# Rebuilding the opening of a gated graph network kernel: split first load, idle-time transposes, moved weight turns

**Trace summary.** The page is one execution under the profiler, slowest core; times in us unless marked ns, Lnnn a source line. Parts: engine busy times, 40 slices in busy tenths (PEclk is TensorE's granted clock), DMA queues, the critical chain, the costliest instruction groups (busy, mean ns, idle before and its releaser), DMA issues.

```text
span 964.9 us, 11929 instructions
## 1 busy us (share of the span) xinstructions
PE 951.7 (99%) x4085; PEld 765.7 (79%) x4085; DVE 705.2 (73%) x1224; ACT 492.1 (51%) x812; POOL 30.5 (3%) x42
## 2 busy tenths in 40 slices
PE   6999999999999999999999999999999999999997
PEld 5888888888888888888888888888888888888886
DVE  6677877678677787767877678766887578866765
ACT  4654456444555456444554455444554455455543
POOL 3000000000000000000000010000000000000000
PEclk9999999999999999999999999999999999999999
DMA  5221342213322233232332323323233222331112
GB/s 218 88 88 44 110 153 87 87 56 116 132 87 87 71 125 109 87 109 74 100 129 72 123 69 102 132 71 107 87 109 130 73 79 87 130 123 52 44 44 87
DMA packets 53378, 93.53 MB, mean 97 GB/s; under 512 B 5866, under 2 KB 38132, under 8 KB 53236
## 3 DMA queue, kind: packets, MB, share of 16 engines
q1 hardware_dynamic: 53344, 93.35, 28.7%
q10 hardware_dynamic: 20, 0.01, 0.0%
HBM read 44.05 MB, written 40.89 MB: 88 GB/s over the span
## 4 chain that ended last, share of the span: by engine, by line
PE 97%; DVE 1%; issue 1%; POOL 0%; ACT 0%; DMA 0%; POOLq 0%; DVEq 0%
PE bank L338 97%; DVE adjT_lo L597 0%; DVE hn_lo L601 0%; PE bank L352 0%; DVE h_last L683 0%; DVE cand L680 0%; DVE stats L606 0%; POOL w_rows L318 0%; DVE hf_lo L601 0%; POOL rstd L314 0%; PE bank L390 0%; DVE h_first L618 0%; DMA x_in<-in_x 0%; ACT cand L577 0%; DVE x_out L673 0%
## 5 line engine op out<-in xcount | busy, mean ns | idle before, releaser
L724 DVE TENSOR_TENSOR rh<-r_buf,hf 128x512 f32<-128x512 f32 x96 | 66.2, 690 | 142.6 <-ACT r_buf L552 141.8
L338 PE MATMUL bank<-adjT_hi,hn_hi 128*128 128x512 f32 x384 | 152.4, 397 | 0.3 <-DVE adjT_lo L597 0.3
L338 PE MATMUL bank<-adjT_lo,hn_hi 128*128 128x512 f32 x384 | 152.1, 396 | 0.0
L338 PE MATMUL bank<-adjT_hi,hn_lo 128*128 128x512 f32 x384 | 152.1, 396 | 0.0
L577 ACT ACTIVATE cand<-bank,gate_bias 128x512 f32<-128x512 f32 x96 | 66.1, 689 | 114.4 <-PE bank L338 114.4
L492 ACT ACTIVATE a_hi<-bank 128x512 fp32r<-128x512 f32 x96 | 57.0, 594 | 118.7 <-PE bank L338 118.7
L597 DVE TENSOR_TENSOR a_lo<-bank,a_hi 128x512 fp32r<-128x512 f32 x96 | 65.7, 685 | 54.8 <-ACT a_hi L492 54.8
L552 ACT ACTIVATE r_buf<-bank,gate_bias 128x512 f32<-128x512 f32 x96 | 66.2, 690 | 72.6 <-PE bank L338 72.6
L492 ACT ACTIVATE u_kept<-bank 128x512 f32<-128x512 f32 x96 | 57.4, 598 | 77.6 <-PE bank L338 77.6
L680 DVE TENSOR_TENSOR cand<-z_buf,cand 128x512 f32<-128x512 f32 x96 | 64.4, 671 | 35.6 <-ACT cand L577 34.1
L338 PEld LDWEIGHTS bank<-adjT_hi,hn_hi 128*128 128x128 f32 x384 | 72.3, 188 | 18.2 <-issue 0.5
(11 more groups left out here) (85 smaller groups left out, 1851.0 us busy)
## 6 DMA issues: line engine op xcount, KB each, us to landing
h_bounce<-h_blocks SPq DMA_DIRECT2D x47, 512.0 KB, 2.6
h_nodes<-h_bounce SPq DMA_DIRECT2D x188, 128.0 KB, 3.0
x_in<-in_x SPq DMA_DIRECT2D x16, 512.0 KB, 4.5
x_out<-x_in SPq DMA_DIRECT2D x16, 512.0 KB, 2.9
f_bounce<-f_blocks SPq DMA_DIRECT2D x15, 512.0 KB, 2.6
f_feats<-f_bounce SPq DMA_DIRECT2D x60, 128.0 KB, 3.1
out<-x_out SPq DMA_DIRECT2D x14, 512.0 KB, 2.8
w_rows<-in_L_gnn_w_w SPq DMA_DIRECT2D x3, 512.0 KB, 8.4
```

The costliest lines, as they stand in the source:

```text
L338: last = pe.matmul(dst[:, :], w, m, start=start and i == 0, stop=stop and i == len(passes) - 1, skip_group_check=onto)
L724: dve.tensor_tensor(rh[:, c, :], r_buf[:, c, :], hf[s][:, c, :], ALU.mult).then_inc(rh_ready, 1)
```

**Timings so far.**

| what | value |
|---|---|
| time, median of 3 runs (lowest to highest) | 966.39 us (966.38 to 966.45) |
| the profiled execution: its own time, its span | 966.73 us, 964.9 us |
| PE busy | 951.7 us (99%) |
| DVE, ACT, POOL busy | 705.2 us, 492.1 us, 30.5 us |
| PE busy between 60 and 950 us | 890.00 us of 890.00 us |
| first work on PE (adjacency has landed) | 7.10 us |
| distance between the first load issues of SyncE (0.73, 1.20, 1.67 us) | 0.47 us |
| four turns of u5 on PE, from 26.26 us | 0.60 us |
| PE busy in the last 15 us (950 to 965) | 9.46 us |

**Task.**

```python
h = relu(layernorm(x))                        # x: (16, 512, 256)
for _ in range(3):
    a  = einsum('nm,bmd->bnd', adj, h)        # a_in and a_out are the same: in_mat = out_mat = adj
    av = concatenate([a, a], -1)
    z  = sigmoid(av @ w3_w.T + w3_b + h @ u3_w.T + u3_b)
    r  = sigmoid(av @ w4_w.T + w4_b + h @ u3_w.T + u3_b)
    hv = tanh(av @ w5_w.T + w5_b + (r * h) @ u5_w.T + u5_b)
    h  = (1 - z) * h + z * hv
out = x + h
```

**Change tried.** The first x goes in four loads, one of each quarter m, ahead of the adjacency. PE runs 28 transposes of the identity before the adjacency is turned. The adjacency is turned into banks 4 to 7 instead of 2 to 5, and u3 into bank 3 ahead of the aggregation. w4 is turned between the two halves of the aggregation as before, w3 and w5 after the u3 product instead of ahead of it, and the preparation of w5 and u5 moves in the queues of ACT and DVE: w5 takes the place that u5 had, u5 goes behind rh_hi and rh_lo. POOL starts on the halves of the weights when the first graph is split (`first_lo`) instead of when it is normalised. The second graph's `take_first` goes behind the sigmoid of z on ACT and behind `keep` on DVE, in slot 0 of every pair.

```diff
--- before.py
+++ after.py
...
         x_loaded = [sem(f"x_loaded{s}") for s in range(SETS)]
+        x0_loaded = [sem(f"x0_loaded{m}") for m in range(M)]
         out_stored = [sem(f"out_stored{s}") for s in range(SETS)]
...
         PREP = [("adj", m) for m in range(M)] + [(n, 0) for n in ("u3", "w4", "w3", "w5", "u5")]
-        PREP_BANK = [2, 3, 4, 5, 6, 7, 6, 7, 6]
-        EARLY = M + 2
+        PREP_BANK = [4, 5, 6, 7, 3, 6, 7, 6, 7]
+        WARMING = 28
         SUMMED = ["w4", "w3", "w5"]
...
                 slot(PAIRS - 1, j, False, True)
+        def loads(p, s):
+
+            return p + s
+
         def hop_count(p, j):
...
             def keep_x(p, s):
-                sp.wait_ge(x_loaded[s], 16 * (p + 1))
+                sp.wait_ge(x_loaded[s], 16 * loads(p, s))
                 sp.dma_start(x_out[s][:, :, :], x_in[s][:, :, :]).then_inc(x_copied[s], 16)
...
                     store_and_refill(p, 0)
-            load_x(0, 0)
+            for m in range(M):
+                sp.dma_start(x_in[0][:, m, :], x_v[0, 0][:, m, :]).then_inc(x0_loaded[m], 16)
             sp.dma_start(adj_rows[:, :, :], adj.rearrange("(q k) n -> q k n", k=M)).then_inc(adj_loaded, 16)
...
             load_weight("u5", u5_w)
-            for s in range(SETS):
-                keep_x(0, s)
+            for m in range(M):
+                sp.wait_ge(x0_loaded[m], 16)
+            sp.dma_start(x_out[0][:, :, :], x_in[0][:, :, :]).then_inc(x_copied[0], 16)
+            keep_x(0, 1)
             pairs(sp, slot)
...
             inverse_deviation(0, 0)
-            pool.wait_ge(normed, 2)
+            pool.wait_ge(first_lo, 2)
             sum_halves("w4")
             sum_halves("w3")
+            sum_halves("w5")
             inverse_deviation(0, 1)
-            sum_halves("w5")
             with pool.Fori(0, PAIRS - 1) as p:
...
                         pe.wait_ge(w_loaded[name], 16)
-                    if i >= EARLY:
+                    if i > M:
                         pe.wait_ge(prep_hi, i - 1)
...
                         if first:
-                            pe.wait_ge(prep_hi, max(m, c) + 1)
-                            pe.wait_ge(prep_lo, max(m, c) + 1)
+                            pe.wait_ge(prep_hi, m + 1 if c == 0 else M + 1)
+                            pe.wait_ge(prep_lo, m + 1 if c == 0 else M + 1)
                         done = products(agg_z[c], [(hn_hi[s][:, m, cols], hn_lo[s][:, m, cols],
...
                     if first and c == 0:
-                        for i in range(M, EARLY):
-                            prepare(i)
+                        prepare(M + 1)
             def hidden_part(p, j, first):
...
                 if first:
-                    for i in range(EARLY, EARLY + 2):
-                        prepare(i)
                     pe.wait_ge(bias_loaded, 16 * len(BIASES))
...
                 hidden_part(p, j, first)
+                if first:
+                    prepare(M + 2)
                 pe.wait_ge(a_hi_ready, unit(p, j))
...
                 if first:
-                    pe.wait_ge(prep_hi, EARLY)
-                    pe.wait_ge(prep_lo, EARLY)
+                    prepare(M + 3)
                 for c in range(C):
...
                 if first:
-                    prepare(len(PREP) - 1)
-                    pe.wait_ge(prep_hi, EARLY + 1)
-                    pe.wait_ge(prep_lo, EARLY + 1)
+                    prepare(M + 4)
+                    pe.wait_ge(prep_hi, M + 3)
+                    pe.wait_ge(prep_lo, M + 3)
                 for c in range(C):
...
             pe.wait_ge(ident_ready, 1)
+            for _ in range(WARMING):
+                pe.transpose(turned[0][:, 0:P], ident[:, :], ident[:, :])
             for m in range(M):
...
             turn_first()
+            prepare(M)
             pairs(pe, slot)
...
                 if first:
-                    for i in range(EARLY, EARLY + 2):
-                        prepare(i)
                     act.wait_ge(bias_turned, 1)
...
                 if first:
+                    prepare(M + 2)
                     act.wait_ge(bias_ready, 3)
...
                 if first:
-                    prepare(len(PREP) - 1)
+                    prepare(M + 3)
                 for c in range(C):
...
                 if first:
+                    prepare(M + 4)
                     split_first(0, 1)
-                if j == 0:
-                    take_first(p, 1)
                 if j == UNITS - 1 and not last:
...
                                    bias=gate_bias[:, 1, c:c + 1]).then_inc(z_ready, 1)
+                if j == 0:
+                    take_first(p, 1)
                 if not last and j >= UNITS - SETS:
...
             split_first(0, 0)
-            for m in range(M):
-                prepare(m)
+            for i in range(M + 1):
+                prepare(i)
             take_first_turned()
-            for i in range(M, EARLY):
-                prepare(i)
+            prepare(M + 1)
             pairs(act, slot)
...
                 return dve.scalar_tensor_tensor(out=dst, in0=src, scalar=0.0, in1=f32(hi), op0=ALU.max, op1=ALU.subtract)
-            def statistics(p, s):
-                dve.wait_ge(x_loaded[s], (p + 1) * 16)
+            def statistics(p, s, first=False):
+                if not first:
+                    dve.wait_ge(x_loaded[s], 16 * loads(p, s))
                 for m in range(M):
+                    if first:
+                        dve.wait_ge(x0_loaded[m], 16)
                     last = dve.bn_stats(stats[:, m, :], x_in[s][:, m, :])
...
                 if first:
-                    for i in range(EARLY, EARLY + 2):
-                        prepare(i)
                     dve.wait_ge(bias_copied, 1)
...
                                           ALU.add).then_inc(bias_ready, 1)
+                    prepare(M + 2)
                     normalise(0, 1)
...
                 if first:
-                    prepare(len(PREP) - 1)
+                    prepare(M + 3)
                 for c in range(C):
...
                     low(rh_lo[:, c, :], rh[:, c, :], rh_hi[:, c, :]).then_inc(rh_lo_ready, 1)
+                if first:
+                    prepare(M + 4)
                 for c in range(C):
...
                     split_first(0, 1)
-                if j == 0:
-                    take_first(p, 1)
-                    if not first:
-                        add_x(p - 1, 1)
+                if j == 0 and not first:
+                    add_x(p - 1, 1)
                 if j == UNITS - 1:
...
                                              op0=ALU.subtract, op1=ALU.mult).then_inc(keep_ready, 1)
+                if j == 0:
+                    take_first(p, 1)
                 if not last and j >= UNITS - SETS:
                     split_first(p + 1, s)
-            statistics(0, 0)
+            statistics(0, 0, first=True)
             normalise(0, 0)
             split_first(0, 0)
-            for m in range(M):
-                prepare(m)
+            for i in range(M + 1):
+                prepare(i)
             take_first_turned()
+            prepare(M + 1)
             statistics(0, 1)
-            for i in range(M, EARLY):
-                prepare(i)
             pairs(dve, slot)
```

**Effect.** The kernel needs nearly the same time, 0.49% more.

The changed kernel took 971.54 us (median of 6 runs, 968.11 to 972.06) against 966.42 us for the kernel before (6 runs, 966.16 to 966.72): a ratio of 1.0049, 95% interval 1.0038 to 1.0059. It is slower by 5.1 us. The profiled execution took 971.82 us, its span is 969.9 us, 5.0 us above the span before.

A forecast was written before the change was run, and what follows sets the result against it. PE was taken to bound the kernel, so only its first 35 us count: 966.4 us less 2.1 gained at the start plus 2.1 waiting for u5, stated as 966.2 us, range 964.8 to 967.8 us.

The forecast's parts named there:

- a gain of about 2.1 us before the end of the w4 product: In the opening: faster adjacency turns, an earlier aggregation and no wait for the sums end the w4 product about 2.1 us earlier.
- the sum: Whole kernel: 966.4 - 2.1 + 2.1 = 966.4 us, stated as 966.2 us because the opening gain may be somewhat larger.
- The new wait for u5, about 2.1 us: Before the w5 product: PE waits for u5's low part, ready at 31.56 us where w3 ends at about 29.5 us.
- Three more loads delay the adjacency by about 0.6 us: At the opening: three more loads ahead of the adjacency delay it about 0.6 us, estimated from 0.47 us between issues.
- The identity turns bring PE to speed and the adjacency's turns take about 1.9 us: At the opening: identity transposes speed PE up, so the 16 adjacency turns take about 1.9 us instead of 3.66 us.
- the way to the other side: At the opening: PE slows again before the adjacency, turns keep 3.66 us, about 968.5 us; slower by over 0.2%: chance 0.13.
- A wait costs its length: At the w5 product: the wait for u5 was counted as about 2.1 us, with no further loss behind it.
- The start of the aggregation at 11.0 us instead of 12.28: At the opening: aggregation starts at about 11.0 us, behind the u3 turn, once PE finishes its turns rather than DVE its queue.
- The steady slots do not change: After the opening: ACT and DVE have slack in the steady slots, so the moved `take_first` costs nothing there.

**Why the prediction was wrong.**

The prediction was 966.2 us with a range of 964.8 to 967.8 us: a gain of about 2.1 us before the end of the w4 product, eaten by a new wait of 2.1 us for u5. Measured were 971.54 us, slower by 5.1 us, interval 1.0038 to 1.0059.

The main cause is that PE rests twice in the rebuilt opening and that each rest can be followed by a stretch at half clock of about 3.4 us. In the profiled run PE stood 2.85 us for the adjacency and then turned it at a granted clock of 0.50 (3.54 us instead of about 2.1), and stood 2.04 us for u5 and then ran the w5 product at 0.50 (4.42 us instead of 2.80). With x in one load and u5 prepared right after w5 both rests go, the clock stays at 1.00, and the kernel takes 965.02 us: 6.5 us less than the full change and 1.4 us less than before. Either edit alone takes away 3.5 us (one load, 968.03 us) or 4.1 us (early u5, 967.40 us) of the measured median.

On the prediction's own scale: the w4 product was to end 2.1 us earlier and the wait for u5 to eat that. It ended 1.35 us later. With x in one load it did end 2.19 us earlier (24.07 against 26.26 us), the w5 product then started at 29.50 us as before, and the four of ten runs in which the clock stayed up took 966.46 to 966.64 us. So the sum was good for a kernel whose adjacency lands as before and whose clock does not fall.

- **The new wait for u5, about 2.1 us: right.** It was read from the queues of ACT and DVE, where u5 went behind `rh_hi` and `rh_lo`. It measured 2.04 us in each of the five profiles that keep this order and leave PE idle there, whatever went on before it.
- **Three more loads delay the adjacency by about 0.6 us: the step that failed first.** It was an estimate from the 0.47 us between load issues, as if the transfers behind them kept their pace. Three such distances are already 1.4 us, and the issue of the adjacency's load did move by that much, from 1.20 to 2.60 us. The adjacency landed at 10.04 us instead of 7.10 in the profiled run, at 8.88 us in the changed kernel's lowest run. The four loads alone, put into the kernel before, made it land at 8.47 us, with times over 2.6 us; in 4 KB instead of 1 KB runs it landed at 7.90 us, with times within 0.6 us. The first packets of the adjacency took 0.8 to 1.0 us in the median behind the small runs, 0.31 us behind one load, and the last ones straggled. The identity turns are not what delays it: without them it landed at 9.79 us.
- **The identity turns bring PE to speed and the adjacency's turns take about 1.9 us: the mechanism was right, its condition was not met.** With x in one load they took 2.10 us right behind the identity turns. In the change a rest of 2.85 us lay between, and they took 3.54 us; with 54 identity turns instead of 28, and so no rest, they took 2.10 us at nearly the same start. The prediction had named the loss of this gain as the way to the other side, at 968.5 us, and gave slower than before by over 0.2% only 0.13.
- **A wait costs its length: the second step that failed.** The prediction counted 2.1 us for u5 and nothing behind it, and gave no reason for that. In the profiled run the wait brought another 1.6 us, since the clock fell 0.75 us after PE went on and the w5 product ran into it. This is not in every execution: with one load, four of ten runs took about 966.5 us and five about 968.6 us. Of the five profiles with this wait of 2.04 us three have the fall behind it.
- **The start of the aggregation at 11.0 us instead of 12.28: wrong by the landing and the clock.** It was 14.65 us. With one load it was 11.12 us, but that near hit is partly luck: the estimate held 0.6 us for a later landing, which is not there with one load, and PE waited 0.56 us for DVE's `adjT_lo`, which was no longer to be what PE waits for.
- **The steady slots do not change: right.** From the first u5 matmul (5.16 us late) to the end of the span (5.0 us late) nothing more was lost or won, and no cost of the moved `take_first` shows beside the wait for u5; it was never tried by itself, nor were the moved banks and weight turns. Once that wait is gone, PE stands 0.4 to 0.5 us for `a_lo` in the second slot, which the prediction did not see.

The rows tell only in part when the clock falls. It fell to 0.50 at 9.9 us, 2.7 us into the rest for the adjacency, in the changed kernel's first profile, and at 10.9 us, after a rest of 2.00 us, with u5 prepared early. In another profile of the changed kernel it stayed at 1.00 through a rest of 1.74 us and one of 2.04 us. Apart from the last microseconds of the span, no profile here has a fall without a rest of at least 2.0 us ahead of it; why such a rest brings it in one execution and not in the next is open.

On turns the Trainium skill's page "TensorE: Matmul & The Clock Gate", section "Part 4: PE-mode transpose", says that transposes do not bring the full clock (its figures there are for bf16, the turns here are f32). The traces here do not agree: from rest to 6.5 us PE ran nothing but identity turns, the weight loads of these turns fell from 231 to 141 ns, and the first clock record, at 6.48 us, reads 1.00. By that sentence the identity turns would be worth nothing anywhere; with one load the adjacency's turns behind them took 2.10 us instead of 3.66.

**What to carry to other kernels.**

A wait that is put on the busy engine of a tight stretch is to be priced with what its clock does afterwards: here 2.04 us of waiting cost up to 3.6 us. Warm-up work (here turns of an identity, to raise the clock) helps only if it lasts until the real work arrives, so take out what makes the landing late, or give it a margin over the latest landing and count what the margin costs: 54 identity turns held PE until 9.77 us in a run whose data was there at 8.0 us, and that kernel took 968.85 us, better than the full change and still 2.4 us slower than before. Before a small load is split further ahead of a big one, look at the run length it leaves: four loads in 1 KB runs moved the landing of the transfer behind them by about 1 to 3 us, and by another amount in each execution.

**What the hardware showed that was not expected.**

- After a rest of PE of 2.04 us the granted clock fell to 0.50 in one profile of the changed kernel and stayed at 1.00 in another. With x in one load the same two cases show as times of 966.5 and about 968.6 us.
- The granted clock of a view may be 1.00 where nothing was recorded yet: before its first record, at 11.3 us in the kernel before, the view shows 1.00, while the turns from 7.10 us went at 0.23 us each, the pace they have at 0.50 in the changed kernel. At the opening the pace of the instructions is the better witness.
- One or two late DMA engines out of 16 hold a whole transfer: in the changed kernel 7/8 of the adjacency's packets had ended by 7.39 us, and the last at 9.58 us, behind packets of 1.57 and 1.65 us. Of the 16 increments of its semaphore 14 had come by 8.04 us and the last two at 9.99 and 10.00 us; with u5 prepared early it was one, at 9.64 us, after 15 by 8.10. The Trainium skill's page "DMA: Bandwidth & Descriptors", section "Why a DMA increments its semaphore by 16 and not by 1", says that only the full 16 mean that all data has landed; the traces agree, as PE, which waits for 16, went on at 10.04 us and not at 8.04.
